# One attention block with a dequantised gate on eight cores: separate gate tables, weights folded into copies, rotations from PSUM, new instruction orders

## The chip, the cores and the metric

The kernel runs on all 8 cores of one Trainium2 chip. The metric is the device time in microseconds of the slowest core, lower is better. Before the change it is 156.72 us, the median of two runs (156.66 and 156.77).

## The reference

x is 1024 x 512 in fp32. Its rows are normalised, go through a low-rank attention with 32 heads, and the result is multiplied by a gate, a dequantised linear layer with SiLU:

```python
xn = layernorm(x)
q  = (rms_norm(xn @ wq_a.T) * q_norm_w) @ wq_b.T        # latent 192 -> 32 heads x (128 + 64)
q_pe = rope(q[..., 128:])
kv = xn @ wkv_a.T                                        # 64 latent + 64 rotary columns
kv_up = (rms_norm(kv[..., :64]) * kv_norm_w) @ wkv_b.T   # 32 heads x (128 keys + 128 values)
k_pe = rope(kv[..., 64:])
scores = (q_nope @ k_nope.T + q_pe @ k_pe.T) * scale     # causal mask, softmax
s = (probs @ v) @ wo.T
W = (W_q - zeros) * scales * scale2 * mask               # 512 x 512, zeros and scales per 16 columns
out = x + s * silu(xn @ W.T + bias)
```

## The kernel before

**Tiling.** Core c owns rows c, c+8, ... of x (128 rows) and computes all heads for them. All cores read all of x for the keys. The keys stay in latent form: key row t is 64 normalised latents and 64 rotated columns (`k_rows`), and each head's key weights are multiplied into its query weights (`query_weights(j)`, 8 packs of 4 heads, loaded as `pack`). So one 128-column key serves all heads, and the values are the same 64 latents (`v_parts`). fp32 products are made of a rounded high part and a remainder, three matmuls per product: a pair of instructions, a copy on ScalarE and a subtraction on VectorE, makes the two parts of each operand.

**Stages.** *Opening:* `row_transposes(0..3)` turn four 128-row tiles of x on TensorE, ScalarE copies them to `x_t` (`rows_taken`); tiles 4 to 7 come already turned from HBM (`load_x_t`). `own_transposes` and `own_products` give the query latents, `key_weight_transposes` the key weights, `key_product(i)` the keys of tile i; VectorE takes the row statistics of all eight tiles (`key_statistics(i)`, from `x_rows`, which lie in the two `wo_raw` buffers). `query_weights(j)`, `queries(j)` and `query_transposes(j)` give the queries of pack j; GpSimd rotates those of packs 2, 4, 6 (`POOL_ROWS`), VectorE those of 0, 1, 3, 5, 7 (`query_rows`). *Units:* 32 units, one for 8 heads and 16 query rows with (g+1) x 128 keys: `scores(u)`, `masked_scores(u)` on VectorE, `softmax_exp(u)` on ScalarE, `prob_transposes(u)`, `prob_parts(u)` and `prob_rests(u)`, `weighted_latents(u)`, `attended_rows(u)`. `output_weights(q)` multiplies the value weights into wo, 8 times in between, from `wo_raw`. *Gate:* `dequantise(k)` on GpSimd, `mask_numbers(k)` on ScalarE and `zero_off(k)` on VectorE make W for `gate_product`, whose tables also lie in `wo_raw` before wo does. *End:* `output_product`, `last_products`, then `gated_sum` and `gated_columns` on VectorE and two stores.

**What sets the order.** Each engine's calls are written out by hand at the end of its block, and each engine takes them strictly in that order; semaphores join them. `BANK_USES` says which of six PSUM banks each product uses and after which other one. All loads are issued by SP, one after the other (lines 431 to 436); `load_pack(j)` for j >= 3 first waits until pack j-3 is used, and everything behind it waits too. `gate_in` counts the four gate loads.

The three calls that the change rearranges most, as they stand before:

```python
def queries_taken(j):        # ScalarE, line 687
    act.wait_ge(qp_ready, j + 1)
    ...
    act.copy(q_row[j % 2][:, :, :], bank_of("q", j)...).then_inc(qp_taken, 1)
def query_rows(j):           # VectorE, lines 948 to 951, from q_row in SBUF
    dve.wait_ge(qp_taken, j + 1)
    ...
```

## Time and profile before

| | |
|---|---|
| median of two runs | 156.72 us (156.66, 156.77) |
| the profiled execution | 156.25 us |
| its span on the slowest core (core 2) | 154.5 us |
| spans of the eight cores | 144.2, 141.7, 154.5, 154.2, 154.1, 154.3, 154.1, 153.9 us |
| busy on core 2: TensorE, VectorE, ScalarE, GpSimd | 146.0, 105.3, 98.1, 38.2 us |
| bytes read by one core | 25.30 MB |

The span runs from the first to the last instruction of a core. Each engine works through its own list; what it waits for stands in the profile as the idle time ahead of an instruction, with the one that released it. In the rows below PE is TensorE, PEld its weight loads, DVE VectorE, ACT ScalarE, POOL GpSimd, SPq the queue of SP. L553 is line 553 of the kernel before. PEclk is the clock granted to TensorE as a share of 2.4 GHz.

### The profile page before, as it was taken

How to read it: one execution, taken by the hardware profiler on the slowest of the kernel's cores; microseconds unless marked ns; L12 is line 12 of the kernel's file. 1: busy time of each engine (PE TensorE's matmuls, PEld its weight loads, DVE VectorE, ACT ScalarE, POOL GpSimd, SP SyncE). 2: the span in 40 equal slices, each digit the busy share in tenths (PEclk: the TensorE clock that was granted, in tenths of full speed). 3: DMA queues.
4: the chain of work that ended last, by engine and by line, in shares of the span. 5: the costliest groups of instructions: out<-in, count | busy, mean ns of one | idle time of the engine just before them, and what ended most of it. 6: DMA issues, size and time to landing. Idle time of an engine off the chain costs nothing.

```text
span 154.5 us, 3458 instructions; the slowest of 8 cores (141.7 to 154.5 us)
## 1 busy us (share of the span) xinstructions
PE 146.0 (94%) x1256; PEld 113.7 (74%) x1256; DVE 105.3 (68%) x277; ACT 98.1 (63%) x252; POOL 38.2 (25%) x53
## 2 busy tenths in 40 slices
PE   6979789999999999999999999999999999999990
PEld 1579668987889789899897646877557657588880
DVE  0655659999968878989997758776736676523134
ACT  3255562479896998985885963778685486533500
POOL 4000493388734126667500000000000000020000
PEclk9999888888888888888888888888888888888886
DMA  5999999952989970000299477854589700000002
GB/s 151 195 319 313 328 309 377 297 200 36 293 243 326 322 284 2 0 4 0 33 279 257 126 229 196 241 179 129 183 272 248 224 6 0 2 0 4 0 0 68
DMA packets 6833, 25.78 MB, mean 167 GB/s; under 512 B 672, under 2 KB 1184, under 8 KB 5536
## 3 DMA queue, kind: packets, MB, share of 16 engines
q1 hardware_dynamic: 6816, 25.56, 55.2%
q8 instruction: 10, 0.16, 0.5%
q14 instruction: 7, 0.06, 0.1%
HBM read 25.30 MB, written 0.26 MB: 165 GB/s over the span
## 4 chain that ended last, share of the span: by engine, by line
PE 78%; DMA 9%; SPq 4%; DVE 4%; issue 2%; ACT 1%; ACTq 0%; DVEq 0%
PE ps_t L553 13%; DMA pack<-q_pack 9%; PE ps_gap L493 6%; PE ps_y L493 5%; PE ps_long L442 5%; PE ps_long L443 4%; PE ps_long L444 4%; PE ps_pv L569 4%; PE ps_pv L573 3%; PE ps_pv L570 3%; PE ps_gap L500 3%; PE ps_y L442 3%; PE ps_y L444 2%; PE ps_y L443 2%; PE ps_long L585 2%; PE ps_short L442 2%
## 5 line engine op out<-in xcount | busy, mean ns | idle before, releaser
L900 DVE TENSOR_TENSOR pt_lo_long<-ps_t,pt_hi_long 128x512 f16<-128x512 f32 (+3 forms) x32 | 17.3, 582 | 5.7 <-ACT pt_hi_long L745 5.6
L745 ACT CAST pt_hi_long<-ps_t 128x512 f16<-128x512 f32 (+3 forms) x32 | 14.6, 509 | 5.9 <-PE ps_t L553 5.8
L885 DVE CUSTOM_DVE_ANT_0 sm_long<-ps_long,causal 128x1024 f32<-128x1024 f32 (+3 forms) x16 | 16.3, 1020 | 1.9 <-PE ps_long L444 1.5
L754 ACT ACTIVATE o_row<-ps_pv,row_rcp 128x64 f32<-128x64 f32 x32 | 10.1, 317 | 10.8 <-PE ps_pv L573 10.2
L553 PE MATMUL ps_t<-ident,p_long 128*128 128x128 f32 x104 | 16.6, 307 | 0.0
L734 ACT ACTIVATE p_long<-sm_long,row_min 128x1024 f32<-128x1024 f32 (+3 forms) x16 | 16.0, 1001 | 0.0
L1140 POOL TENSOR_TENSOR gate<-gate,rope_k 128x512 f32<-128x512 f32 x1 | 1.3, 1277 | 59.1 <-DVE gate L870 59.1
L553 PEld LDWEIGHTS ps_t<-ident,p_long 128*128 128x128 f32 x104 | 13.6, 156 | 0.5
L442 PE MATMUL ps_long<-k_hi,q_hi 128*128 128x512 f32 (+2 forms) x32 | 13.7, 427 | 0.0
L569 PEld LDWEIGHTS ps_pv<-v_parts,pt_hi_long 128*128 128x128 f16 x104 | 8.4, 103 | 6.1 <-issue 4.0
L443 PE MATMUL ps_long<-k_lo,q_hi 128*128 128x512 f32 (+2 forms) x32 | 12.3, 385 | 0.0
L444 PE MATMUL ps_long<-k_hi,q_lo 128*128 128x512 f32 (+2 forms) x32 | 12.3, 385 | 0.0
L900 DVE TENSOR_TENSOR pt_lo_short<-ps_t,pt_hi_short 128x512 f16<-128x512 f32 (+3 forms) x16 | 7.6, 487 | 6.8 <-ACT pt_hi_short L745 6.7
L569 PE MATMUL ps_pv<-v_parts,pt_hi_long 128*128 128x64 f16 x104 | 11.2, 202 | 0.0
L570 PE MATMUL ps_pv<-v_parts,pt_hi_long 128*128 128x64 f16 x104 | 11.1, 201 | 0.0
L1091 POOL TENSOR_TENSOR b_lo<-pack,b_hi 128x256 fp32r<-128x256 f32 x8 | 5.9, 738 | 18.2 <-ACT b_hi L711 17.8
L493 PE MATMUL ps_gap<-wo_raw 128*64 128x512 f32 x32 | 10.2, 724 | 0.0
L885 DVE CUSTOM_DVE_ANT_0 sm_short<-ps_short,causal 128x512 f32<-128x512 f32 (+3 forms) x16 | 7.8, 485 | 3.4 <-PE ps_short L444 3.3
L493 PE MATMUL ps_y<-wo_raw 128*64 128x512 f32 x32 | 9.8, 699 | 0.0
L745 ACT CAST pt_hi_short<-ps_t 128x512 f16<-128x512 f32 (+3 forms) x16 | 6.6, 427 | 4.9 <-PE ps_t L553 4.3
L734 ACT ACTIVATE p_short<-sm_short,row_min 128x512 f32<-128x512 f32 (+3 forms) x16 | 9.1, 569 | 0.4 <-DVE row_min L885 0.3
L585 PE MATMUL ps_long<-gate,x_t 128*128 128x128 f32 x64 | 9.2, 299 | 0.0
(284 smaller groups left out, 397.1 us busy)
## 6 DMA issues: line engine op xcount, KB each, us to landing
wo_raw<-wo_t SPq DMA_DIRECT2D x8, 1152.0 KB, 6.8
pack<-q_pack SPq DMA_DIRECT2D x8, 768.0 KB, 9.8
wo_raw<-x SPq DMA_DIRECT2D x8, 256.0 KB, 8.8
x_t<-x_cols SPq DMA_DIRECT2D x4, 256.0 KB, 13.8
wo_raw<-w_scale SPq DMA_DIRECT2D x1, 1024.0 KB, 11.2
wo_raw<-w_zero SPq DMA_DIRECT2D x1, 1024.0 KB, 13.8
x_t<-w_int SPq DMA_DIRECT2D x1, 1024.0 KB, 15.7
x_t<-w_mask SPq DMA_DIRECT2D x1, 1024.0 KB, 17.7
```

The source lines that it names most:

```text
L442: pe.matmul(dst, a_hi, w_hi, start=first, stop=False)
L443: pe.matmul(dst, a_hi, w_lo, start=False, stop=False)
L444: return pe.matmul(dst, a_lo, w_hi, start=False, stop=last)
L493: mm = pe.matmul(dst[rows, :], w[:, D:D + KL], w[:, 0:D], start=True, stop=True)
L553: mm = pe.transpose(ps_t[k % 2][:, (b % 4) * P:(b % 4 + 1) * P], probs[:, b * P:(b + 1) * P], ident[:, :])
L569: pe.matmul(ps_pv[:, 0:KL], hi[:, blk], v_parts[:, b, 0:KL], start=b == 0, stop=False)
L570: pe.matmul(ps_pv[:, 0:KL], hi[:, blk], v_parts[:, b, KL:2 * KL], start=False, stop=False)
L585: mm = pe.matmul(kv[i // 4][:, i % 4, :], x_t[:, i, k * P:(k + 1) * P], wkva_c[:, k, :], start=k == 0, stop=k == KT - 1)
L734: act.activation(probs[:, 0:width], masked[:, 0:width], ACT.Exp, scale=-1.0, bias=row_min[:, u:u + 1], accum_out=row_sum[:, u:u + 1]).then ...
L745: act.copy(hi[:, c * BANK:c * BANK + width], ps_t[k % 2][:, 0:width]).then_inc(pt_hi, 1)
L885: dve.tensor_tensor_reduce(masked[:, 0:width], ps[:, start:start + width], causal[:, S - width:S], -SCALE, -MASKED, ALU.add, ALU.min, row_ ...
L900: dve.tensor_tensor(lo[:, cols], ps_t[k % 2][:, 0:width], hi[:, cols], ALU.subtract).then_inc(pt_done, 1)
```

## The change

- **Gate tables.** `gate_scale` and `gate_zero` get buffers of their own (2 x 1 MB), so their loads no longer wait for the row statistics, and wo can be loaded into `wo_raw` before the gate is made. Taking the zeros off moves from VectorE (`zero_off`, removed) to GpSimd (`dequantise`, now three instructions for each of four slices), behind a new conversion on ScalarE (`weight_numbers`). `gate_rows` is loaded ahead of wo. The room comes from a smaller DMA scratch buffer.
- **Norm weights.** `kv_norm_w` is no longer multiplied into the key rows (`key_weights` on VectorE, removed). It is a scale per partition in the copies of the turned keys (`keys_taken`, `key_rests`) and of the turned attended latents (`attended_columns`, `attended_column_rests`), which become an activation with a scale and a `scalar_tensor_tensor`.
- **Row norm of the queries.** The query latents leave without their 1/rms; `queries_taken` applies it as a scale, and the rotary tables are multiplied by it once (`query_row_scales`).
- **Rotations.** For packs 0, 1, 3, 5, 7 VectorE reads the rotary columns from PSUM, ScalarE copies only the other 64 of 128, and waits until VectorE has read (`turn_ready`). The key tables have half the columns (128 KB per half, not 256), and GpSimd's last step becomes a subtraction and an addition over half the columns each.
- **Loads.** The key weights, the query weights and the own tables (256, 384 and 161 KB) are issued by ScalarE at its start. SP's order is new.
- **Orders.** The lists of TensorE, ScalarE, VectorE and GpSimd and `BANK_USES` are new. `own_transposes` and `key_weight_transposes` now come first, all four `row_transposes` come ahead of `key_product(0)`, and `key_product(4)`, `key_product(5)` and `key_transposes(0)` move up.

```diff
 BANK_USES = [
-    [("qt", 1), ("w", 4), ("qt", 3), ("q", 5), ("q", 6), ("turn", 2), ("w", 7), ...
+    [("w", 1), ("w", 2), ("qt", 1), ("q", 4), ("w", 5), ("q", 5), ("turn", 0), ...
...
-    gate_scale, gate_zero = [w[:, :, 0:D] for w in wo_raw]
+    gate_scale, gate_zero = [sb(name, [P, KT, D]) for name in ("gate_scale", "gate_zero")]
...
         def load_wo(q):
-            if q < 2:
-                sp.wait_ge(deq_done, KT)
+            if q == 0:
+                sp.wait_ge(k_stats, NT)
+            elif q == 1:
+                sp.wait_ge(k_stats, NT // 2)
+                sp.wait_ge(x_turned, NT // 2)
...
-        load_own(); load_x(0); load_key_weights(); load_x(1); load_x(2); load_query_weights(); load_own_tables(); load_x(3)
-        load_pack(0); load_x(4); load_pack(1); load_key_rope(0); load_pack(2); load_x_t(4); load_x_t(5); load_x(5)
...
+        load_own(); load_x(0); load_x(1); load_x(2); load_x(3); load_pack(0); load_x_t(4); load_key_rope(0); load_x_t(5)
+        load_x_t(6); load_own_mask(); load_pack(1); load_pack(2); load_x(4); load_x_t(7); load_x(5); load_x(6); load_pack(3)
+        load_x(7); load_pack(4); load_key_rope(1); load_pack(5); load_pack(6); load_pack(7); load_wo(1); load_gate_tables()
+        load_gate_zeros(); load_gate_weights(); load_gate_mask(); load_gate_rows(); load_wo(0); load_wo(2); load_wo(3)
...
     def _(act):
+        def load_key_weights():
+            act.dma_start(wkva[:, :], wkv_a).then_inc(wkva_in, 16)
...
         def queries_taken(j):
+            if j not in POOL_ROWS:
+                act.wait_ge(turn_ready, 2 * rows_before(j) + 2)
+            cols = slice(0, HW if j in POOL_ROWS else KL)
+            act.activation(q_row[j % 2][:, :, cols], bank_of("q", j)...[:, :, cols],
+                           ACT.Copy, scale=own_rms[:, :]).then_inc(qp_taken, 1)
...
+        def weight_numbers(k):
+            act.copy(w_gate[:, k, :], w_gate_int[:, k, :]).then_inc(weights_ready, 1)
...
-            rope = q_row[j % 2][:, :, KL:HW]
+            rope = bank_of("q", j)[:, :].rearrange("p (h c) -> p h c", h=QUAD)[:, :, KL:HW]
...
+            pool.wait_ge(weights_ready, k + 1)
+            pool.tensor_tensor(w_gate[:, k, :], w_gate[:, k, :], gate_zero[:, k, :], ALU.subtract).then_inc(zero_taken, 1)
             pool.wait_ge(zero_taken, k + 1)
             pool.tensor_tensor(w_gate[:, k, :], w_gate[:, k, :], gate_scale[:, k, :], ALU.mult).then_inc(scaled, 1)
```

TensorE's opening, from its first data to the last key product ahead of the first pack, before the change. `wo_raw1` holds x tiles 0 to 3 (L592 turns one), `p_short0` the own rows, `sm_short0` the key weights, `sm_long0` the query weights; L585 with x8 is two key products.

```order
L592 MATMUL ps_long<-ident,wo_raw1 128x128 x4
L621 MATMUL ps_short<-ident,p_short0 128x128 x4
L592 MATMUL ps_t1<-ident,wo_raw1 128x128 x4
L592 MATMUL ps_t0<-ident,wo_raw1 128x128 x4
L628 MATMUL ps_y<-ident,sm_short0 128x128 x4
L636 MATMUL ps_pv<-sm_long0,own_t 128x192 x4
L585 MATMUL ps_long<-gate,x_t 128x128 x8
L592 MATMUL ps_long<-ident,wo_raw1 128x128 x4
L604 MATMUL ps_short<-ident,qn 128x128 x2
L585 MATMUL ps_long<-gate,x_t 128x128 x8
```

The same place after the change:

```order
L618 MATMUL ps_short<-ident,p_short0 128x128 x4
L625 MATMUL ps_y<-ident,sm_short0 128x128 x4
L589 MATMUL ps_long<-ident,wo_raw1 128x128 x4
L589 MATMUL ps_t1<-ident,wo_raw1 128x128 x4
L633 MATMUL ps_pv<-sm_long0,own_t 128x192 x4
L589 MATMUL ps_t0<-ident,wo_raw1 128x128 x4
L589 MATMUL ps_long<-ident,wo_raw1 128x128 x4
L582 MATMUL ps_long<-gate,x_t 128x128 x16
L601 MATMUL ps_short<-ident,p_long1 128x128 x2
```

The fourth x tile stood between the second and the third key product and now stands ahead of all four.

TensorE from the first pack to the second query product, before. L456 and L461 are `query_weights`, L472 to L477 `queries`, L585 x4 one key product.

```order
L461 MATMUL ps_t0<-pack0 64x64 x4
L456 MATMUL ps_y<-pack1 64x64 x8
L461 MATMUL ps_y<-pack1 64x64 x4
L472 MATMUL ps_t1<-b_hi0,qn_hi 128x512
L473 MATMUL ps_t1<-b_lo0,qn_hi 128x512
L474 MATMUL ps_t1<-b_hi0,qn_lo 128x512
L476 MATMUL ps_t1<-b_hi0,qn_hi 128x512
L477 MATMUL ps_t1<-b_hi0,qn_lo 128x512
L456 MATMUL ps_t0<-pack2 64x64 x8
L461 MATMUL ps_t0<-pack2 64x64 x4
L585 MATMUL ps_long<-gate,x_t 128x128 x4
```

And after, where L595 is `key_transposes(0)`:

```order
L458 MATMUL ps_t0<-pack0 64x64 x4
L582 MATMUL ps_long<-gate,x_t 128x128 x8
L453 MATMUL ps_gap<-pack1 64x64 x8
L458 MATMUL ps_gap<-pack1 64x64 x4
L469 MATMUL ps_t1<-b_hi0,qn_hi 128x512
L470 MATMUL ps_t1<-b_lo0,qn_hi 128x512
L471 MATMUL ps_t1<-b_hi0,qn_lo 128x512
L473 MATMUL ps_t1<-b_hi0,qn_hi 128x512
L474 MATMUL ps_t1<-b_hi0,qn_lo 128x512
L595 MATMUL ps_short<-ident,sm_long1 128x128 x4
L453 MATMUL ps_gap<-pack2 64x64 x8
L458 MATMUL ps_gap<-pack2 64x64 x4
```

Two key products stand ahead of pack 1 and the key transposes ahead of pack 2; before, nothing did.

ScalarE around the first query copies, before (L687 is `queries_taken`, L711 to L719 the high parts of a pack, L807 `keys_taken`):

```order
L711 CAST b_hi<-pack 128x8x64
L687 COPY q_row<-ps_t 128x512
L717 CAST b_hi<-ps_t 128x4x64
L719 CAST b_hi<-ps_t 64x2x64 x2
L687 COPY q_row<-ps_t 128x512
L807 CAST k_hi<-ps_short 128x512
L687 COPY q_row<-ps_t 128x512
```

And after, where L698 is `queries_taken`:

```order
L723 CAST b_hi<-pack 128x8x64
L729 CAST b_hi<-ps_gap 128x4x64
L731 CAST b_hi<-ps_gap 64x2x64 x2
L698 ACTIVATE q_row<-ps_t,own_rms 128x4x64
L827 ACTIVATE k_hi<-ps_short,rows_own 128x512
L704 CAST q_hi<-ps_t 128x4x8x16
L698 ACTIVATE q_row<-ps_y,own_rms 128x4x64
L698 ACTIVATE q_row<-ps_t,own_rms 128x512
```

The first query copy moved behind the high parts of pack 2. The two with 128x4x64 wait for VectorE's reads; the third, for GpSimd's pack 2, does not.

## Rows read from the trace of the kernel before

**Rows 1.** Spans and mean granted clocks of cores and dies

```profile
core 0: 144.2 us, clock 0.996
...
core 2: 154.5 us, clock 0.826
...
die 1 (median of its cores): 154.1 us, clock 0.828
```

**Rows 2.** Core 2's stretches: length; busy PE, PEld, DVE, ACT, POOL (instructions); PEclk; DMA share; GB/s

```profile
6.00:22.00 16.00, 13.34 (x147) 11.69 (x145) 9.14 (x27) 8.40 (x23) 4.26 (x6) 0.91 1.00 311
22.00:150.00 128.00, 127.51 (x1101) 99.94 (x1098) 92.37 (x242) 87.89 (x227) 32.38 (x39) 0.81 0.51 154
```

**Rows 3.** The same for core 0, whose last matmul starts at 139.9 us

```profile
22.00:139.00 117.00, 110.87 (x1100) 86.04 (x1096) 91.07 (x241) 87.07 (x228) 32.49 (x39) 1.00 0.51 168
```

**Rows 4.** TensorE's opening on core 2: start, us, idle before and releaser

```profile
8.64 1.09 PE L592 MATMUL ps_t<-ident,wo_raw 128*128 128x128 f32 x8 [1.05 <-DMA wo_raw<-x]
...
10.14 1.54 PE L636 MATMUL ps_pv<-sm_long,own_t 128*128 128x192 f32 x8
11.52 1.95 PE L585 MATMUL ps_long<-gate,x_t 128*128 128x128 f32 x16
13.30 0.60 PE L592 MATMUL ps_long<-ident,wo_raw 128*128 128x128 f32 x4
...
18.35 0.77 PE L456 MATMUL ps_y<-pack 128*64 128x64 f32 x16 [1.07 <-DMA pack<-q_pack]
...
21.46 0.77 PE L456 MATMUL ps_t<-pack 128*64 128x64 f32 x16 [0.54 <-DMA pack<-q_pack]
```

**Rows 5.** VectorE meets x tile 3, core 2

```profile
12.10 0.69 DVE L955 BATCH_NORM_STATS2 o_row<-wo_raw 128x6 f32<-128x512 f32 x1 [2.19 <-DMA wo_raw<-x]
```

**Rows 6.** SP's issues of the opening, core 2

```profile
1.66 0.42 SPq L381 DMA_DIRECT2D sm_short<-wkv_a  x1
...
3.07 0.43 SPq L384 DMA_DIRECT2D sm_long<-wqa_t  x1
3.54 0.43 SPq L387 DMA_DIRECT2D rows_own<-own_tables  x1
4.02 0.67 SPq L396 DMA_DIRECT2D wo_raw<-x  x1
```

**Rows 7.** ScalarE's table load and first own statistic, core 2

```profile
0.74 1.28 ACT L764 ACT_TABLE_LOAD   x1 [0.74 <-PEq L1213]
...
4.59 0.29 ACT L768 ACTIVATE own_rstd<-own_mv,ln_eps 128x1 f32<-128x1 f32 x1 [2.36 <-DVE own_mv L922]
```

**Rows 8.** Stretches of the opening, core 2 (columns as in rows 2)

```profile
4.00:8.00 4.00, 3.59 (x28) 2.10 (x24) 2.52 (x8) 1.10 (x3) 0.00 (x0) 1.00 0.99 207
...
16.00:20.00 4.00, 2.93 (x54) 2.50 (x53) 2.62 (x9) 2.72 (x10) 1.81 (x4) 0.81 1.00 323
```

**Rows 9.** Single operations on core 2: duration min/median/max in ns

```profile
L916 DVE TENSOR_TENSOR x_t<-x_t,wo_raw x4: 679/686/1239, 62.0 to 71.6; 128x512 f32<-128x512 int32 x4
L760 ACT CAST x_t<-x_t x4: 608/615/652, 62.7 to 73.6; 128x512 f32<-128x512 int32 x4
L1112 POOL TENSOR_TENSOR x_t<-x_t,wo_raw x4: 1275/1284/1289, 62.8 to 72.9; 128x512 f32<-128x512 f32 x4
...
L948 DVE TENSOR_TENSOR turn_a<-q_row,rows_own x5: 414/425/536, 22.6 to 78.2; 128x256 f32<-128x256 f32 x5
...
L949 DVE TENSOR_TENSOR turn_b<-q_row,rows_own x5: 410/418/943, 23.1 to 78.5; 128x256 f32<-128x256 f32 x5
```

**Rows 10.** ScalarE and TensorE ahead of the gate product, core 2

```profile
125.03 1.06 ACT L745 CAST pt_hi_long<-ps_t 128x512 f16<-128x512 f32 x2
...
127.11 0.32 ACT L754 ACTIVATE o_row<-ps_pv,row_rcp 128x64 f32<-128x64 f32 x1
...
129.62 4.38 PE L500 MATMUL ps_gap<-x_t,own_t 128*128 128x512 f32 x8
```

**Rows 11.** The end on VectorE, core 2

```profile
149.15 0.69 DVE L1029 TENSOR_TENSOR p_short<-ps_y,gate 128x512 f32<-128x512 f32 x1 [5.72 <-PE ps_y L444]
```

328 lines of the change are left out of this document (171 added, 157 removed), and 19 rows, old and new, of the table BANK_USES.

## The prediction

> **What bounds the kernel now.** I read the spans of the cores first. Core 0 needs 144.2 us at a granted clock of 0.996, core 2 needs 154.5 us at 0.826, and die 1 stands with core 2 [rows 1]. So the metric is the time of the cores with the low clock, and core 2 is the one to read. Next the busy time by stretch on that core: between 22 and 150 us TensorE is busy 127.51 of 128.00 us at a granted clock of 0.81, while VectorE is busy 92.37 and ScalarE 87.89 us [rows 2]. The reader is to see that nothing but TensorE counts there: 0.49 us is all that any wait costs in five sixths of the span. On core 0, with its full clock, the same stretch still has 6.13 us of idle TensorE (117.00 less 110.87) [rows 3], but that core is 10 us ahead and decides nothing. That leaves the opening: between 6 and 22 us TensorE is busy 13.34 of 16.00 us [rows 2], so 2.66 us are idle, and three waits make it up, in order of time: 1.05 us for an x tile, 1.07 us for pack 1 and 0.54 us for pack 2 [rows 4]. All three are waits for DMA. Last the end: from the last full product at 149.15 us VectorE sets the pace with the sums and the store [rows 11], and the change leaves those instructions as they are.
>
> The total that scheduling can give back on core 2 is therefore 2.66 + 0.49 = 3.15 us, 2.0% of the time. The matmuls themselves stay the same in number and shape.
>
> **The change part by part.**
>
> *Packs 1 and 2 (a gain).* Ahead of pack 1 TensorE now has two more key products, ahead of pack 2 also the key transposes. A pair of key products takes 1.95 us at the full clock [rows 4]; at 0.81 that is 2.4 us, an estimate from that row. Pack 1 comes later in the byte stream: it now has three turned x tiles and a mask ahead of it (3 x 0.262 + 0.066 MB) but no x tile 4 and a 0.13 MB rotary table, so it is 0.69 MB further back. At 323 GB/s [rows 8] that is 2.1 us: it lands at about 20.4 in place of 18.3 us. Pack 2 is 0.43 MB further back, 1.3 us, so at 22.8 in place of 21.4 us. TensorE, followed by durations of the trace, reaches pack 1 at about 20.3 and pack 2 at 23.2 us. So the first wait shrinks from 1.07 to about 0.1 us and the second goes. Gain 1.07 + 0.54 - 0.1 = 1.5 us. What is late next is pack 1 itself, with no spare time.
>
> *x tile 3 ahead of the key products (a loss).* VectorE, with 2.19 us of idle ahead, starts on tile 3 at 12.10 us, so that is when it lands [rows 5]. Before, TensorE turned it only at 13.30 and had begun the key products at 11.52 us [rows 4]; now all of them stand behind it. Loss 12.10 - 11.52 = 0.6 us. The total of bytes up to tile 3 is the same (2.13 MB now, 2.16 before), so I leave its landing where it is. The 1.05 us wait for tile 1 is part of this: own rows and key weights now go first, but whatever it saves is waited for again at tile 3.
>
> *Loads issued by ScalarE.* Three issues of 0.42 to 0.43 us leave SP's queue [rows 6], so SP is up to 1.3 us further after x tile 3. But the DMA engines are already 0.99 busy between 4 and 8 us, at 207 GB/s [rows 8], so an earlier issue queues longer. I take 0; bounds are -0.5 us (the mean of the stretch before 4 us could rise) and +0.9 us (see the second rival). ScalarE's table load slides by the same 1.3 us, from 0.74 to about 2.1 us, and with its 1.28 us it ends before the own statistics want it at 4.59 us [rows 7].
>
> *Gate.* VectorE loses four L916 of 0.69 us, ScalarE gains four conversions like L760 of 0.62 us, GpSimd four like L1112 of 1.28 us [rows 9]. I cost all at nothing: ScalarE has 40 us idle in 128, GpSimd 96 [rows 2]. The cover that can go is in the last slice: `mask_numbers(3)` now stands behind `attended_rows(26)`. ScalarE ends L745 at 126.09, then 0.32 + 0.62 us for the two, then 1.28 us on GpSimd: 128.3 us, and the gate product starts at 129.62 us [rows 9, 10]. Spare time 1.3 us; every further us of delay is one on TensorE.
>
> *Wo, tables, weights.* wo now loads while units run; TensorE's waits for it before are within the 0.49 us of idle time [rows 2], so 0. The two multiplications of the key rows, the shorter query copies and the rotations from PSUM shorten chains of VectorE and ScalarE that TensorE waits for nowhere after 22 us. Of the 0.49 us there I take 0.2 us as gone; bounds -0.5 and +0.5 us, for a new order can open as many small gaps as it closes.
>
> *The new wait.* `queries_taken(j)` for five packs now waits for two reads of VectorE (L948 and L949, 0.42 us each at the median [rows 9]). Behind it on ScalarE stand exponentials and high parts, and TensorE waits for those. I take 0, since ScalarE is idle 31% of the stretch; the high end is the last rival.
>
> Sum against the profiled execution of 156.25 us (span 154.5 and 1.75 around it): -1.5 + 0.6 - 0.2 = -1.1, so 155.1 us. The median of the two runs is 0.47 us above that execution, so the forecast is 156.72 - 1.1 = 155.6 us.
>
> **The rivals.**
>
> *More is recovered.* The x tiles land earlier since SP issues them sooner, and the loss of 0.6 us goes too: all but 0.5 us of the opening's idle time is filled. That is -2.2 - 0.4 = -2.6 us, 154.1 us. For it: x tile 3 is issued at 4.02 us before and, three issues sooner, at about 2.7 now [rows 6]. Against: the engines' share of 0.99.
>
> *The change doesn't do what it says: nothing is gained.* The three loads of ScalarE (0.82 MB) compete with x tiles 1 to 3 instead of standing among them. If the two queues share evenly, 0.5 MB more has passed before x tile 1 is there; at 207 GB/s that is 2.5 us, so tile 1 lands near 11.1 us, and own products and two turns (1.38 + 0.6 + 0.6 us [rows 4]) follow it, to 13.6 us in place of the 12.7 that I reckon with. That costs 0.9 us of the 1.1: 156.5 us. The Trainium skill (DMA: Bandwidth & Descriptors, section "Issuing engines are not separate DMA queues") says that DMAs started by different engines run on the same 16 DMA engines and interleave, and that starting them from several engines saves only the sequencer's time. The share of 0.99 before the change agrees; by that rule this rival holds.
>
> *The clock.* The low clock is not there at once: core 2 has 1.00 between 4 and 8 us and 0.81 from 16 us on [rows 8]. If all cores were granted what core 0 has, the time would be 144.2 + 1.75 = 146 us. Against: six of eight cores hold 0.81 to the end, and the work of TensorE is the same.
>
> *Slower: ScalarE held by VectorE.* If VectorE is always behind when a query copy comes up, each of the five holds ScalarE for 0.42 + 0.42 us at least, and up to 0.54 + 0.94 us [rows 9]: 4.2 to 7.4 us. It decides from the point where ScalarE's idle time beside a unit is used up. On core 2 its 40 us of idle take it up; if none did, the time would be 156.7 - 1.1 + 5 = 160.6 us. The Trainium skill (SBUF — State Buffer, section "SBUF: two separate sides") says that a VectorE operation with two SBUF inputs is blocked for the whole of a GpSimd operation that reads SBUF. The 943 ns of L949 against its 410 agree with that; read from PSUM these two would have one SBUF input, so by the rule the short price of 4.2 us is the right one.
>
> **How the numbers follow.** Forecast (the opening's pack waits go, tile 3 costs some): 0.56. More recovered: 0.12, of which 0.04 beyond 3.1 us. Nothing gained: 0.23. Clock: 0.03. ScalarE held: 0.06, of which 0.05 beyond 2%. Two per cent, 3.1 us, is about what a measurement of this kernel can tell from no change. Faster by over 2%: 0.04 + 0.03 = 0.07. Slower: 0.05. Within: 0.88. The range takes in "more recovered" at 154.1 us and "nothing gained" with the open +0.5 us of new gaps: 153.9 to 157.1 us.
>
> **What the profile after would show.** Right: TensorE idle between 6 and 22 us falls from 2.66 to about 1.5 us, with an x tile as the longest wait and packs 1 and 2 below 0.3 us; the stretch to the last product stays at over 99% busy with a granted clock of 0.81; the own-table and key-weight loads appear on ScalarE's queue. Wrong if: TensorE waits for x tile 1 until 11 us (nothing gained); ScalarE's idle ahead of L698 is put down to VectorE and TensorE shows idle time behind it (slower); the gate product waits for GpSimd; or core 2 is granted another clock.

## The result and the profile after

The changed kernel takes 143.22 us (median of 11 runs) against 156.73 us of the kernel before (median of 10): a ratio of 0.9135, interval 0.9096 to 0.9175. The forecast was 155.6 us with a range of 153.9 to 157.1, so the time lies far outside it.

Both kernels can run with all cores at the full granted clock or with one or more pairs of cores near 0.82; the ratio of 0.9135 sets 10 runs of the kernel before, all at the times of the low clock (156.35 us and more), against runs of the changed kernel of which 1 in 12 was low, while the experiments below compare runs at the full clock alone and give beside each ratio how many runs fell.

The page of the profiled execution of after (142.41 us), its spans and its stretches on core 6, the slowest; the columns are those of [rows 1] and [rows 2]:

```profile
span 140.6 us, 3466 instructions; the slowest of 8 cores (138.6 to 140.6 us)
...
PE 130.2 (93%) x1256; PEld 100.1 (71%) x1256; DVE 100.9 (72%) x272; ACT 100.3 (71%) x256; POOL 43.5 (31%) x59
```

```profile
core 0: 138.6 us, clock 0.994
...
core 2: 140.1 us, clock 0.997
...
core 6: 140.6 us, clock 0.999
...
die 0 (median of its cores): 139.4 us, clock 0.999
die 1 (median of its cores): 139.2 us, clock 0.997
```

```profile
6.00:22.00 16.00, 13.08 (x143) 12.03 (x141) 9.74 (x29) 7.50 (x19) 3.88 (x7) 1.00 0.98 310
22.00:136.20 114.20, 112.28 (x1103) 86.31 (x1102) 89.07 (x239) 91.28 (x235) 38.07 (x44) 1.00 0.50 170
```

The reader is to see two things. First, every core now has what only cores 0 and 1 had before [rows 1]: a mean granted clock of 0.99 to 1.00. Second, at that clock TensorE idles 114.20 - 112.28 = 1.92 us in the long stretch, where core 0 of before idled 6.13 [rows 3]. The profiled core 6 is 154.5 - 140.6 = 13.9 us shorter than core 2 before; core 0 before, at the full clock, was already 10.3 us shorter than core 2. So some 10 us are the clock and 3.6 us the schedule in these two executions (the medians below say 2 us).

TensorE's opening on core 6 (start, us, what it does, idle before and releaser), to set beside [rows 4]:

```profile
8.43 0.66 PE L618 MATMUL ps_short<-ident,p_short 128*128 128x128 f32 x4 [1.21 <-DVE p_short L948]
...
10.22 0.66 PE L589 MATMUL ps_t<-ident,wo_raw 128*128 128x128 f32 x4 [0.27 <-DMA wo_raw<-x]
10.71 1.47 PE L633 MATMUL ps_pv<-sm_long,own_t 128*128 128x192 f32 x8
12.02 0.60 PE L589 MATMUL ps_t<-ident,wo_raw 128*128 128x128 f32 x4
12.45 0.60 PE L589 MATMUL ps_long<-ident,wo_raw 128*128 128x128 f32 x4
12.89 3.74 PE L582 MATMUL ps_long<-gate,x_t 128*128 128x128 f32 x32
...
21.12 0.69 PE L453 MATMUL ps_gap<-pack 128*64 128x64 f32 x16 [1.44 <-DMA pack<-q_pack]
...
24.00 0.69 PE L453 MATMUL ps_gap<-pack 128*64 128x64 f32 x16 [0.15 <-DVE b_hi L935]
```

L589 turns x tiles, L582 is the key products, all four in one stretch, L453 starts a pack. The waits did not go, they moved: 1.21 us for the own rows, 0.27 for a tile, 1.44 for pack 1. TensorE is busy 13.08 us of the 16, so 2.92 us are idle, against 13.03 busy on core 0 and 13.34 on core 2 of before (at its lower clock).

Why the own rows are late is on VectorE:

```profile
6.04 0.69 DVE L940 BATCH_NORM_STATS2 own_stat<-own 128x6 f32<-128x512 f32 x1 [6.04 <-DMA own<-x_own]
...
6.86 0.66 DVE L953 BATCH_NORM_STATS2 wkva_stat<-sm_short 128x6 f32<-128x512 f32 x1
```

They land at 6.04 us on this core (5.08 on core 0), though SP still issues them first, and the key weights, which ScalarE now issues beside them, are there as well. VectorE also takes the key weights' statistics before it normalises the own rows (at 7.83 us, 1.79 us behind the landing; before it was 1.47 us). In the kernel before, the first of these instructions starts at 3.65 us on core 2:

```profile
3.65 0.69 DVE L920 BATCH_NORM_STATS2 own_stat<-own 128x6 f32<-128x512 f32 x1 [3.65 <-DMA own<-x_own]
```

### The profile page after: what moved, and what is told of

It is laid out like the page before. It is cut to its first block, busy times and chain, and to the rows that moved or that the text cites. A ratio compares the mean times of both kernels' runs of the same rounds, so it can differ in the third digit from the quotient of the medians.

```text
span 140.6 us, 3466 instructions; the slowest of 8 cores (138.6 to 140.6 us)
## 1 busy us (share of the span) xinstructions
PE 130.2 (93%) x1256; PEld 100.1 (71%) x1256; DVE 100.9 (72%) x272; ACT 100.3 (71%) x256; POOL 43.5 (31%) x59
## 4 chain that ended last, share of the span: by engine, by line
PE 66%; DMA 14%; DVE 9%; SPq 5%; issue 2%; ACT 2%; ACTq 0%; DVEq 0%
PE ps_t L550 11%; DMA pack<-q_pack 9%; PE ps_gap L490 5%; DMA wo_raw<-wo_t 5%; PE ps_y L490 4%; PE ps_long L439 4%; PE ps_long L441 4%; PE ps_long L440 4%; PE ps_pv L566 3%; PE ps_pv L570 3%; PE ps_pv L567 3%; PE ps_y L439 3%; PE ps_gap L497 2%; PE ps_y L441 2%; PE ps_short L439 2%
## 5 line engine op out<-in xcount | busy, mean ns | idle before, releaser
L550 PE MATMUL ps_t<-ident,p_long 128*128 128x128 f32 x104 | 14.2, 275 | 0.0
L439 PE MATMUL ps_long<-k_hi,q_hi 128*128 128x512 f32 (+2 forms) x32 | 12.3, 384 | 0.0
L550 PEld LDWEIGHTS ps_t<-ident,p_long 128*128 128x128 f32 x104 | 11.7, 140 | 0.6
L1132 POOL TENSOR_TENSOR x_t<-x_t,gate_zero 128x512 f32<-128x512 f32 x4 | 5.1, 1281 | 21.3 <-ACT x_t L773 21.3
L440 PE MATMUL ps_long<-k_lo,q_hi 128*128 128x512 f32 (+2 forms) x32 | 11.2, 351 | 0.0
L566 PE MATMUL ps_pv<-v_parts,pt_hi_long 128*128 128x64 f16 x104 | 10.1, 193 | 0.0
L567 PE MATMUL ps_pv<-v_parts,pt_hi_long 128*128 128x64 f16 x104 | 10.1, 193 | 0.0
L1137 POOL TENSOR_TENSOR x_t<-x_t 128x512 f32<-128x512 f32 x4 | 5.1, 1281 | 15.6 <-ACT x_t L778 15.5
L490 PE MATMUL ps_gap<-wo_raw 128*64 128x512 f32 x32 | 8.6, 617 | 0.7 <-DMA wo_raw<-wo_t 0.6
L490 PE MATMUL ps_y<-wo_raw 128*64 128x512 f32 x32 | 8.3, 592 | 0.0
L582 PE MATMUL ps_long<-gate,x_t 128*128 128x128 f32 x64 | 8.0, 278 | 0.0
## 6 DMA issues: line engine op xcount, KB each, us to landing
gate_scale<-w_scale SPq DMA_DIRECT2D x1, 1024.0 KB, 13.9
```

What stands on the lines that cost most here:

```text
L439: pe.matmul(dst, a_hi, w_hi, start=first, stop=False)
L440: pe.matmul(dst, a_hi, w_lo, start=False, stop=False)
L490: mm = pe.matmul(dst[rows, :], w[:, D:D + KL], w[:, 0:D], start=True, stop=True)
L550: mm = pe.transpose(ps_t[k % 2][:, (b % 4) * P:(b % 4 + 1) * P], probs[:, b * P:(b + 1) * P], ident[:, :])
L566: pe.matmul(ps_pv[:, 0:KL], hi[:, blk], v_parts[:, b, 0:KL], start=b == 0, stop=False)
L567: pe.matmul(ps_pv[:, 0:KL], hi[:, blk], v_parts[:, b, KL:2 * KL], start=False, stop=False)
```

## The experiments

Each kernel was run in turn with the kernel before, in groups that share one chip. "Low" counts runs in which cores were granted 0.82 or so; the times given are medians at the full clock.

| group | before: low of all | before, full clock |
|---|---|---|
| the first comparison | 10 of 10 over 156.3 us | none |
| a_loads, b_actloads, a_pe, b_pe | 5 of 9 | 145.5 us |
| b_head, b_tail, b_open, after_again | 12 of 28 | 145.1 us |
| b_qn_late, b_x3_early, b_open2, a_pack1 | 16 of 23 | 146.2 us |
| after_third, a_x3_late, a_unfold, a_pack1_again | 0 of 20 | 145.0 us |
| a_x3_late_again, b_x3_early_again | 2 of 17 | 145.0 us |

The kernel before thus runs in 145 us too, when its clock holds. A low run costs it 11 to 13 us. It is always whole pairs of cores (0 and 1, 2 and 3, ...) that are low, from one pair to three in a run; the cores beside them keep 0.91 to 1.00.

### Which part keeps the clock: loads or TensorE's opening

**a_loads**: the changed kernel with SP issuing all loads, in the order of before up to the packs; wo and the gate tables keep the changed order.

```diff
-        load_key_weights(); load_query_weights(); load_own_tables(); root_loaded(); ...        # ScalarE
+        root_loaded(); ...
-        load_own(); load_x(0); load_x(1); load_x(2); load_x(3); load_pack(0); load_x_t(4); ...  # SP
+        load_own(); load_x(0); load_key_weights(); load_x(1); load_x(2); load_query_weights(); ...
```

> The changed kernel with the loads issued as before (all by SP, in the order before; only wo(1) ahead of the gate tables as changed). Theory 'loads': the granted clock falls to 0.81 on most cores because of when the first loads arrive; with the old loads the time is back near 155 us and at least six cores show a clock near 0.83. Rival 'TensorE's order' (the opening with the own rows and the key weights first keeps the clock): the clock stays at 0.99 to 1.00 on all cores and the time is 142 to 145 us, longer than the change only by a wait for packs of up to 2 us. Rival 'neither' (it lies in what comes after the opening, or in chance): as the second, and a_pe keeps the clock too.

Measured: 148.12 us, 0 of 4 low, ratio 1.0196 (1.0160 to 1.0232). TensorE on core 6, and two stretches of it (columns as in [rows 2]):

```profile
8.34 0.66 PE L628 MATMUL ps_short<-ident,p_short 128*128 128x128 f32 x4 [1.78 <-DVE p_short L949]
...
21.41 1.16 PE L592 MATMUL ps_long<-gate,x_t 128*128 128x128 f32 x8 [3.85 <-DMA x_t<-x_cols]
23.41 2.07 PE L592 MATMUL ps_long<-gate,x_t 128*128 128x128 f32 x8 [0.84 <-DMA x_t<-x_cols]
```

```profile
24.00:26.00 2.00, 2.00 (x17) 1.78 (x18) 0.00 (x0) 0.00 (x0) 0.00 (x0) 0.50 0.95 331
6.00:30.00 24.00, 17.33 (x152) 15.31 (x151) 10.51 (x32) 8.18 (x22) 5.41 (x8) 0.86 0.94 304
```

The same stretch on core 6 of the changed kernel:

```profile
6.00:30.00 24.00, 20.84 (x209) 17.90 (x209) 16.64 (x46) 13.45 (x33) 7.55 (x12) 1.00 0.99 316
```

No core comes near 0.82 without the new loads, in four runs, so the hold does not seem to be theirs. The orders of the changed kernel want x tiles 4 and 5 ahead of packs 1 and 2; with the old loads TensorE waits 3.85 and 0.84 us for them. The changed kernel has waits of its own there, so what is added between 6 and 30 us is 20.84 - 17.33 = 3.5 us of idle time. Behind the long wait the clock is at 0.50, the lower of TensorE's two levels (1.2 GHz), and a key product (x8) takes 2.07 us instead of 1.16: TensorE's busy time is 132.6 us, against 130.2 in the changed kernel. Idle time and lower clock together make the 6.0 us between the spans of these two cores (146.6 and 140.6); the medians, on different chips, are 148.12 and 143.2 us.

**b_actloads**: the kernel before with the three loads issued by ScalarE, nothing else.

```diff
-        load_own(); load_x(0); load_key_weights(); load_x(1); load_x(2); load_query_weights(); load_own_tables(); load_x(3)
+        load_own(); load_x(0); load_x(1); load_x(2); load_x(3)
...
+        load_key_weights(); load_query_weights(); load_own_tables(); root_loaded(); own_deviations(); ...  # ScalarE
```

> The kernel before with the loads of key weights, query weights and own tables issued by ScalarE, all else as before. Theory 'loads': the granted clock stays at 0.99 to 1.00 on all cores and the time is 142 to 146 us. Rival 'TensorE's order' or 'neither': clocks near 0.83 on most cores, 155 to 157 us.

Measured: 146.8 us, 3 of 7 low, ratio 1.0088 (1.0054 to 1.0122). Alone, issuing from ScalarE costs 1.2 us; 3 low of 7 beside 5 of 9 show no effect on the clock.

**a_pe** and **b_pe** exchange only TensorE's opening. The first is the changed kernel with the old one, the second the kernel before with the new one:

```diff
-        warm_up(2, 4); row_transposes(0); own_transposes(); row_transposes(1); row_transposes(2); key_weight_transposes()
-        own_products(); key_product(0); key_product(1); row_transposes(3); query_latent_transposes(); key_product(2)
-        key_product(3); query_weights(0)
+        warm_up(2, 4); own_transposes(); key_weight_transposes(); row_transposes(0); row_transposes(1); own_products()
+        row_transposes(2); row_transposes(3); key_product(0); key_product(1); key_product(2); key_product(3)
+        query_latent_transposes(); query_weights(0)
```

> The changed kernel with TensorE's opening in the order before (up to the fourth key product), all else as changed. Theory 'loads': clock 0.99 to 1.00, 142 to 145 us. Rival 'TensorE's order': clocks near 0.83 on most cores, 154 to 157 us. Rival 'neither': clock 0.99 to 1.00, as 'loads'.

> The kernel before with TensorE's opening in the new order (own rows, key weights, all four x tiles, then four key products), all else as before. Theory 'loads': clocks near 0.83 on most cores, 155 to 158 us. Rival 'TensorE's order': clock 0.99 to 1.00 on all cores, 142 to 146 us. Rival 'neither': as 'loads'.

Measured: a_pe 3 of 5 low, 144.7 us; b_pe 0 of 4 low, 146.8 us, ratio 1.0100 (1.0067 to 1.0133). The clock goes with TensorE's order, in both directions, on few runs. In the old kernel that order costs 1.3 us. Only two runs of a_pe were at the full clock, so its 144.7 us is a rough figure.

**b_head** and **b_tail** are the kernel before with one half of that order each: own rows and key weights turned first, or x tile 3 first and the key products in one stretch.

```diff
-        warm_up(2, 4); row_transposes(0); own_transposes(); row_transposes(1); row_transposes(2); key_weight_transposes()
+        warm_up(2, 4); own_transposes(); key_weight_transposes(); row_transposes(0); row_transposes(1); row_transposes(2)   # b_head
...
-        own_products(); key_product(0); key_product(1); row_transposes(3); query_latent_transposes(); key_product(2)
-        key_product(3); query_weights(0)
+        own_products(); row_transposes(3); key_product(0); key_product(1); key_product(2); key_product(3)                 # b_tail
+        query_latent_transposes(); query_weights(0)
```

> Kernel before, with only the first half of TensorE's new opening: the transposes of the core's own rows and of the key weights ahead of those of x tiles 0 to 2; the key products stand as before (0 and 1, then x tile 3's and the query latents' transposes, then 2 and 3). Theory A (what TensorE does up to 10 us, and how long it stands still there, decides whether the clock falls): no run falls to 0.81, all are near 146 us. Theory B (the four key products in one stretch decide): the same mix as the kernel before on this chip, near half of the runs at 156 to 157 us with two or more cores at 0.82 and the others near 145.5. Theory C (the fall is chance, whatever the order): a mix too, so B and C are told apart by the next run.

> Kernel before, with only the second half of TensorE's new opening: x tile 3's transposes ahead of the key products, these four in one stretch, the query latents' transposes behind them. Theory A: the mix of the kernel before, near half of the runs at 156 to 157 us. Theory B: every run keeps the clock, 145 to 147 us. Theory C (chance): a mix in both.

Measured: b_head 8 of 12 low, ratio 0.9986 (0.9933 to 1.0038); b_tail 1 of 12 low, 146.2 us, ratio 1.0065 (1.0037 to 1.0093). The key products' half holds the clock; theory A falls, and chance (C) is hard to keep with 8 against 1 on one chip (at the rate of 12 in 28 of the kernel before, one low run or none in 12 would come up about once in 80 times).

**b_x3_early** and **b_qn_late** part that half again:

```diff
-        own_products(); key_product(0); key_product(1); row_transposes(3); query_latent_transposes(); key_product(2)
+        own_products(); row_transposes(3); key_product(0); key_product(1); query_latent_transposes(); key_product(2)    # b_x3_early
+        own_products(); key_product(0); key_product(1); row_transposes(3); key_product(2); key_product(3)               # b_qn_late
+        query_latent_transposes(); query_weights(0)
```

> Kernel before with one of the two moves inside TensorE's key products: the query latents' transposes go behind key product 3, x tile 3's transposes stay between products 1 and 2. Theory B (the four key products in one stretch keep the clock, shown so far by 1 low run of 16 against 27 of 49 where they are parted): they are still parted, by one group of four transposes, so a mix, 4 or more of 12 runs at 156 us. Rival B2 (the query latents' transposes between them are what lets the clock fall, or the split product that they make start sooner): at most 2 of 12 runs low. At full clock 145 to 146.5 us either way.

> Kernel before with the other of the two moves: x tile 3's transposes ahead of the key products; the query latents' transposes stay between products 1 and 2 and products 3 and 4. Theory B: parted still, a mix, 4 or more of 12 low. Rival B3 (x tile 3's place decides: TensorE stands or works elsewhere than in the stretch from 12 to 14 us): at most 2 of 12 low. B2 and B3 exclude each other; if neither run is low, either move alone is enough. At full clock 145 to 146.5 us.

(The first of these says 27 of 49; the runs give 25 of 49.) Measured beside 16 low of 23 of the kernel before: b_x3_early 2 of 12 low, ratio 1.0008 (0.9953 to 1.0062); b_qn_late 6 of 12 low, ratio 1.0009 (0.9981 to 1.0037). Theory B, one unbroken stretch of key products, falls: the products of b_x3_early are still parted. By its own count b_x3_early has most of the effect (2 of 12 or fewer, at a rate of 16 in 23, is not chance): one group of four transposes, 0.60 us of TensorE, and moving it costs nothing at the full clock. Whether the other move has a share is open: 6 of 12 can be told neither from 16 of 23 nor, with certainty, from 2 of 12.

**a_x3_late** (run twice) is the reverse: that group back between the products, in the changed kernel.

```diff
-        row_transposes(2); row_transposes(3); key_product(0); key_product(1); key_product(2); key_product(3)
+        row_transposes(2); key_product(0); key_product(1); row_transposes(3); key_product(2); key_product(3)
```

> The changed kernel with one group of four transposes put back where the kernel before has it: x tile 3's, between key products 1 and 2. Everything else is the changed kernel's. Theory B3 (that group's place decides whether the clock falls): 4 or more of 12 runs at 155 to 157 us with a pair of cores at 0.82. Rival B4 (it takes the whole new opening; one group alone does not bring the fall back): at most 2 of 12 low. At full clock 143 to 144.5 us.

> The kernel of a_x3_late once more, for the clock on another chip. If the kernel before falls here in a third of its runs or more, this run decides: theory B3 (the place of x tile 3's transposes) 4 or more of 12 low; rival B4 (the whole new opening, or the time of the products) at most 2 of 12 low. If the kernel before does not fall, it says nothing on the clock. At full clock 0.98 to 0.99 of the kernel before (142 to 143 us).

> The kernel of b_x3_early once more. Where the kernel before falls in a third of its runs or more: at most 2 of 12 low by theory B3; a mix like the kernel before's if the 2 of 12 were luck. At full clock 0.998 to 1.004 of the kernel before.

Measured: a_x3_late 142.23 us, 0 of 6 low, ratio 0.9831 (0.9789 to 0.9874); again 142.34 us, 0 of 6 low, ratio 0.9826 (0.9793 to 0.9858); b_x3_early again 0 of 12 low, ratio 1.0004 (0.9972 to 1.0035). On these two chips the kernel before fell in 0 of 20 and 2 of 17 runs, so none of the three says anything on the clock. What they do say: at the full clock this kernel was 0.7 us ahead of the changed one on the same chip (142.23 against 142.97), with intervals that overlap.

### What the change is worth at one clock

**after_again**, **after_third**: the changed kernel beside the kernel before on two more chips.

> The changed kernel itself, as it stands, on this chip and in these rounds, for the count of runs that keep the clock and for a comparison at full clock. Theory 'the change keeps the clock and saves 1 to 2 per cent besides': at least 9 of 10 runs within 142 to 144.5 us, the fast runs of before near 145.5. Rival 'the other chip made the difference' (the first comparison ran elsewhere): a mix like the kernel before's, near half of the runs at 156 us.

> The changed kernel itself, as the anchor of this group of runs: 142.4 to 144.2 us at full clock, at most 2 of some 11 runs at 155 us or more.

Measured: 143.15 us, 1 of 11 low, ratio 0.9879 (0.9836 to 0.9923); 142.97 us, 0 of 9 low, ratio 0.9877 (0.9838 to 0.9916). With the first comparison, in which 1 of 12 fell, 2 of 32 runs are low. At one clock the change is worth 1.2%.

It would be worth more if its slowest cores were like its others. In the 30 runs without a core near 0.82, 186 of the 240 core spans have a mean clock of 0.993 or more and a median of 139.2 us; the other 54, at 0.971 to 0.992, have 141.0 us, and in 26 of the 30 runs the slowest core, which sets the time, is one of these (in the kernel before in 18 of 62 runs). The profile of after_again shows how this comes about on one of them. On core 4 the own rows land at 6.10 us, TensorE waits 2.55 us for them, and the clock stands at 0.50 up to 14 us; on core 2 of the same execution they land at 4.21 us and the wait is 0.66 us. First core 4 with one of its stretches, then core 2:

```profile
8.49 1.12 PE L618 MATMUL ps_short<-ident,p_short 128*128 128x128 f32 x4 [2.55 <-DVE p_short L948]
...
11.96 2.77 PE L633 MATMUL ps_pv<-sm_long,own_t 128*128 128x192 f32 x8
```

```profile
12.00:14.00 2.00, 2.00 (x8) 2.00 (x8) 0.00 (x0) 1.07 (x2) 0.00 (x0) 0.50 0.93 314
```

```profile
6.60 0.66 PE L618 MATMUL ps_short<-ident,p_short 128*128 128x128 f32 x4 [0.66 <-DVE p_short L948]
...
9.76 1.47 PE L633 MATMUL ps_pv<-sm_long,own_t 128*128 128x192 f32 x8
```

Core 4 ends after 142.1 us, core 2 after 137.9 us. So the late own rows cost twice on that core, by the wait and by the lower level behind it.

**b_open**: the kernel before with the whole new opening (SP's and ScalarE's loads, TensorE's order, ScalarE's own rows first).

```diff
-        warm_up(2, 4); row_transposes(0); own_transposes(); row_transposes(1); row_transposes(2); key_weight_transposes()
+        warm_up(2, 4); own_transposes(); key_weight_transposes(); row_transposes(0); row_transposes(1); own_products()
-        load_own(); load_x(0); load_key_weights(); load_x(1); load_x(2); load_query_weights(); load_own_tables(); load_x(3)
-        load_pack(0); load_x(4); load_pack(1); load_key_rope(0); load_pack(2); ...
+        load_own(); load_x(0); load_x(1); load_x(2); load_x(3); load_pack(0); load_x_t(4); load_key_rope(0); load_x_t(5)
+        load_x_t(6); load_own_mask(); load_pack(1); load_pack(2); load_x(4); ...
```

> Kernel before with the changed kernel's opening: the key weights, query weights and own tables issued by ScalarE, SyncE's order of loads up to the gate tables, TensorE's order to the fourth key product, and ScalarE's own rows first. The gate, the norm weights, the row norm, the rotations, and every order behind 20 us stay as they were. Theory 'the clock is the opening's': no run falls (over 8 of 10 at full clock). At full clock, theory 'the opening earns the rest too': 142.5 to 144 us; rival 'the rest of the change earns it' (fewer DVE operations, copies that scale, the later orders): 145 to 147 us, no better than the kernel before at full clock (145.5).

Measured: 152.8 us, 4 of 8 low, ratio 1.0514 (1.0445 to 1.0584). VectorE on core 5:

```profile
16.87 0.20 DVE L988 COPY qn<-qn 128x64 f32<-128x64 f32 x1
24.27 0.69 DVE L954 BATCH_NORM_STATS2 o_row<-wo_raw 128x6 f32<-128x512 f32 x1 [7.20 <-DMA wo_raw<-x]
```

It stands still for 7.20 us at x tile 4's statistics, a tile that the new order loads late, with the query weights behind it; TensorE then waits 5.31 us, and the clock is at 0.50 between 24 and 30 us. This kernel also has the products in one stretch and x tile 3's group ahead of them, and yet 4 low runs: the new order of TensorE's opening alone does not keep the clock.

**b_open2** mends it.

```diff
-        key_statistics(3); key_variances(0); query_latents(); key_statistics(4); key_sums(0); ...
-        ... query_rows(1); key_rests(0); key_statistics(5)
+        key_statistics(3); key_variances(0); query_latents(); key_sums(0); ...
+        ... query_rows(1); key_rests(0); key_statistics(4); key_statistics(5)
```

> The opening of b_open, mended where it stood still: there VectorE waited 7.2 us for x tile 4, which the new order of loads brings late, with everything of the first query weights behind it. Here x tile 4's statistics stand behind the second query rows on VectorE, as in the changed kernel. Gate, norms, row norm, rotations and all later orders are those of before. Theory 'the opening earns the 2 us that the change has at full clock': 142.5 to 144 us at full clock. Rival 'the rest of the change earns them': 145 to 147 us. Clock: by theory B (key products in one stretch) at most 2 of 12 runs low; b_open, which had the stretch too, was low in 4 of 8, so rival D (the stop of 5 us behind the opening, and the clock coming back from 1.2 GHz, is a second place to fall) expects few here as well, and rival C2 (the loads by ScalarE undo what the stretch does) expects a mix.

Measured: 148.75 us, 0 of 6 low, ratio 1.0171 (1.0118 to 1.0224). So the opening alone costs 1.7%. It is not the loads from ScalarE that let the clock of b_open fall, for they are here too and no run fell, where the kernel before fell in 16 of 23. What b_open has besides is the stop of 5.31 us; whether its low runs fell there is not known, as only a run at the full clock was traced. In its long stretch, on core 5, TensorE idles about as much as on core 0 of before (117.00 - 111.57 = 5.43 us):

```profile
22.00:139.00 117.00, 111.57 (x1099) 86.50 (x1100) 94.02 (x250) 88.52 (x232) 34.66 (x42) 0.99 0.51 170
```

**a_unfold**: VectorE's removed work put back into the changed kernel, orders and loads kept. The maximum of the key latents with themselves stands for the product with the norm weights.

```diff
-            rope = bank_of("q", j)[:, :].rearrange("p (h c) -> p h c", h=QUAD)[:, :, KL:HW]
-            dve.wait_ge(qp_ready, j + 1)
+            rope = q_row[j % 2][:, :, KL:HW]
+            dve.wait_ge(qp_taken, j + 1)
...
+            dve.tensor_tensor(latents, latents, latents, ALU.max).then_inc(k_rows_ready, 1)
...
+            dve.tensor_tensor(w_gate[:, k, :], w_gate_int[:, k, :], gate_zero[:, k, :], ALU.subtract).then_inc(zero_taken, 1)
```

> The changed kernel with the work that it took off VectorE put back, every order and load kept: the rotated columns are read from the rows that ScalarE copied instead of from PSUM, one more pass of VectorE over the scaled key latents in each half (a maximum of the latents with themselves, in place of the product with the norm weights), and the four subtractions of the gate's zeros on VectorE instead of a copy on ScalarE and a subtraction on GpSimd. Theory 'the folds earn what the change has at full clock': 145 to 148 us. Rival 'the later orders earn it and VectorE has the room' (busy 101 of 141 us): 143 to 144.5 us, within 0.5% of the changed kernel. The clock should stay in both (at most 2 of 12 low).

Measured: 157.47 us, 0 of 6 low, ratio 1.0841 (1.0777 to 1.0905, from the four faster runs). VectorE's busy time rose by only 4.4 us (105.3 against 100.9). The largest new wait of VectorE is in one group; out<-in, count, busy and mean ns, then the idle time ahead of it on core 1:

```profile
L970 DVE TENSOR_TENSOR turn_a<-q_row,rows_own 128x256 f32<-128x256 f32 x5 | 2.1, 426 | 9.8 <-issue 7.2 <-ACT q_row L696 2.6
```

The same group in the changed kernel, core 6, two of its tiles:

```profile
L971 DVE TENSOR_TENSOR turn_a<-ps_y,row_tables 128x256 f32<-128x256 f32 x2 | 0.8, 424 | 0.1
L971 DVE TENSOR_TENSOR turn_a<-ps_gap,row_tables 128x256 f32<-128x256 f32 x2 | 0.8, 422 | 0.3 <-issue 0.3
```

For pack 5, the copy on ScalarE and the rotation on VectorE:

```profile
56.85 1.18 ACT L745 ACTIVATE p_long<-sm_long,row_min 128x1024 f32<-128x1024 f32 x1
...
58.00 0.70 ACT L696 ACTIVATE q_row<-ps_gap,own_rms 128x512 f32<-128x512 f32 x1
```

```profile
58.79 0.42 DVE L970 TENSOR_TENSOR turn_a<-q_row,rows_own 128x256 f32<-128x256 f32 x1 [2.84 <-issue]
```

Read from the copied rows, five rotations make VectorE wait 9.8 us. The view names no releaser here, but the rotation starts 0.09 us after the copy ends, and that copy stands behind an exponential on ScalarE; TensorE waits in turn for masked scores, once for 2.51 us. The subtractions of the zeros wait for nothing. Over the span of 155.9 us on this core TensorE is busy 134.6 us, against 130.2 of 140.6 on core 6 of the changed kernel: 10.9 us more idle time, and 4.4 us more busy time, for the clock goes down behind some of the waits (0.83 in the mean between 60 and 70 us and again between 80 and 90 us). The time was beyond what either theory expected. So the fold's worth is hardly the instructions saved; most of it is, by these rows, a wait between two engines that is gone, with orders built on that. It is not shown by an experiment of its own: the three pieces were put back together, and how much each adds was not separated.

### Are the opening's waits time?

**a_pack1** (run twice): pack 1 issued earlier, own rows normalised ahead of the key weights' statistics.

```diff
-        ... load_x_t(4); load_key_rope(0); load_x_t(5)
-        load_x_t(6); load_own_mask(); load_pack(1); load_pack(2); ...
+        ... load_x_t(4); load_key_rope(0); load_pack(1)
+        load_x_t(5); load_x_t(6); load_own_mask(); load_pack(2); ...
-        own_statistics(); key_weight_statistics(); own_rows_normalised(); ...
+        own_statistics(); own_rows_normalised(); key_weight_statistics(); ...
```

> The changed kernel with two of its waits attacked: pack 1 is issued ahead of x tiles 5 and 6 of the transposed half (TensorE waited 1.44 us for it at 21.12), and VectorE normalises the own rows ahead of the key weights' statistics (TensorE waited 1.21 us at 8.43, 0.75 of it behind those statistics). Theory 'TensorE's waits in the opening are time': 141.2 to 142.8 us at full clock against 143.3 of the changed kernel. Rival 'the next transfer is late instead' (the transposed x tiles and packs come at the rate of the DMA queue, 310 GB/s and full from 8 to 30 us): 143 to 144 us. For the clock: if its stops protect it, more than 2 of 12 runs fall to 155 us or more.

> The kernel of a_pack1 beside the changed kernel on one chip. If the earlier pack 1 and the earlier own rows are worth something: 0.5 to 1% below after_third at full clock (142 to 143 us). If the next transfer is late instead: within 0.4% of it.

Measured: 144.1 us, 0 of 6 low, ratio 0.9851 (0.9789 to 0.9912); again 143.59 us, 1 of 12 low, ratio 0.9915 (0.9880 to 0.9951), where after_third had 142.97. Nothing is gained. TensorE on core 5, which ends after 139.1 us:

```profile
9.84 0.66 PE L589 MATMUL ps_t<-ident,wo_raw 128*128 128x128 f32 x4 [1.34 <-DMA wo_raw<-x]
...
18.79 1.16 PE L582 MATMUL ps_long<-gate,x_t 128*128 128x128 f32 x8 [0.39 <-DMA x_t<-x_cols]
...
23.25 0.69 PE L453 MATMUL ps_gap<-pack 128*64 128x64 f32 x16 [0.65 <-DMA pack<-q_pack]
```

The two waits of 1.21 and 1.44 us became waits of 1.34, 0.39 and 0.65 us for the transfers behind. The DMA engines have no spare time there (share 0.98 between 6 and 22 us). The slowest core of this execution is another, core 4 with 142.7 us. There the own rows still land at 6.14 us, TensorE waits 1.79 us for them and 0.68 us for the key weights, and the clock is at 0.50 from 10 to 14 us. So on the core that sets the time the own rows were not made early.

## Why the prediction was wrong, point by point

**"What bounds the kernel now".** The failed step. I read 0.826 on six cores as a property of this work on these cores, from one profiled execution, and concluded that "nothing but TensorE counts there" and that the total to win was 3.15 us. The same page showed two cores at 0.996 doing the same work in 144.2 us [rows 1]. The runs show the kernel before without a core near 0.82 in 62 of 97 runs elsewhere, near 145 us. Of the 13.5 us between 156.73 and 143.22 some 11.5 are the clock and 2.0 the schedule. The case that came nearest, **"The clock"** at 146 us, had a chance of 0.03; its counter-argument ("the work of TensorE is the same") was no argument, since the order of the work was what changed.

**Core 0 "decides nothing".** With the clock back, cores like it set the time. Its 6.13 us of idle TensorE [rows 3] were nearer to the room for scheduling than the 0.49 of core 2; on core 6 after, 1.92 us are left. That core 0 was slow among its kind, though: core 1, at 0.995 too and done after 141.7 us, idles 3.84 us.

```profile
22.00:136.00 114.00, 110.16 (x1101) 85.88 (x1102) 91.01 (x240) 87.06 (x228) 32.30 (x38) 1.00 0.50 173
```

So 1.9 to 4.2 us of the idle time went, and the medians at one clock give 2.0 us.

**"Packs 1 and 2 (a gain)", -1.5 us.** Did not come: TensorE's idle time between 6 and 22 us is 2.92 us, not the 1.5 that I expected to see. Pack 1 was expected to make TensorE wait 0.1 us and did so for 1.44 at 21.12 us; my 20.4 us for its landing was 0.7 too early. Pack 2 was right in its order of size: TensorE arrives at 24.00, after 0.15 us for VectorE. Most of the stretch's idle time stays, because the bytes set it: in a_pack1, with pack 1 issued earlier, the waits moved to the transfers behind it.

**"x tile 3 ahead of the key products (a loss)", +0.6 us.** TensorE waited for tile 3 not at all. The products still began at 12.89 instead of 11.52 us, 1.4 us later: tile 3's turn (0.44 us of it) now stands ahead of them, and 1.48 us of waits for the own rows and a tile where there were 1.05. That makes 0.87 us of it; the rest I cannot account for. In the kernel before, b_x3_early puts the price of the move at zero (1.0008), and b_tail that of both moves at 0.65%.

**"Loads issued by ScalarE", 0 us.** The mechanism named in the rival "nothing is gained" is there, but it hit the own rows (6.04 us), not x tile 1, and where it hits hardest the lower level of the clock comes behind the wait (after_again, core 4, the slowest of its execution). The term had no place for that. By itself it costs 0.9% (b_actloads). Under the new orders the changed loads are worth some 4.9 us (a_loads, on another chip), probably by SP's reordering for the greater part, as the waits that came were for turned x tiles. I had costed the parts one by one, each against the old order of all the others.

**"Gate", 0 us.** Right: the gate product starts behind no wait.

```profile
118.21 3.65 PE L497 MATMUL ps_gap<-x_t,own_t 128*128 128x512 f32 x8
```

**"Wo, tables, weights", -0.2 us.** Mis-sized, for the same reason as above: at 0.81 TensorE hides these waits (0.49 us idle of 128), at 1.00 they are what is left.

**"The new wait", 0 us, and its rival of 160.6 us.** Right: ScalarE waits for VectorE's rotations 0.28 us once.

```profile
37.54 0.48 ACT L698 ACTIVATE q_row<-ps_y,own_rms 128x256 f32<-128x256 f32 x1 [0.28 <-DVE turn_b L972]
```

I looked only at the wait that was added. The one that was taken away, VectorE's for ScalarE's copy, is worth more (a_unfold).

**What stays open.** Why the place of one group of transposes matters to the clock. b_x3_early shows it on one chip, in one direction; b_open had the new order and fell in 4 of 8 runs; the reverse test met chips on which the kernel before hardly fell. Of low runs only the kernel before has a trace. In it all six low cores lose their clock between 14 and 15 us, with the second pair of key products, the one behind x tile 3's group, begun at 13.65 to 14.24 us; but cores 0 and 1 begin the same work at 15.03 and 13.86 us and keep theirs. That the changed kernel holds its clock where the kernel before does not is shown by counts: 1 low run of 12 against 10 of 10 in the first comparison, and 1 of 11 against 12 of 28 on the chip of after_again.

## What to carry to other kernels

If cores of one execution differ in granted clock, the faster ones show a second state of the same kernel: forecast both, and give the chance of a change between them a real weight. Compare at one clock to judge a schedule, and count the low runs beside it. Within the full clock look at the slowest core: a wait of 2.5 us in the opening was followed by the lower level, and the two cost that core some 4 us. Orders, loads and folds of a tuned kernel are fitted to one another: undone singly, parts of this change cost from 1% (a_pe) to 10% (a_unfold), except x tile 3's place, which gained 0.5% when undone (a_x3_late), and added singly none gained anything, although together they save 1.2%.

## What the hardware showed

- **The low clock is neither certain nor a matter of a whole die.** On core 2 of before the granted clock is 1.00 between 12 and 14 us, with TensorE busy throughout, then 0.95 and 0.81 in the next two microseconds. The other five low cores fall in the same microsecond (0.85 to 0.94 between 14 and 15 us, 0.81 behind it). Three stretches of core 2, then one of core 6:

```profile
12.00:14.00 2.00, 2.00 (x19) 1.81 (x18) 1.64 (x8) 0.49 (x4) 0.00 (x0) 1.00 0.93 270
14.00:15.00 1.00, 1.00 (x10) 1.00 (x10) 0.00 (x0) 1.00 (x3) 0.00 (x0) 0.95 1.14 399
15.00:16.00 1.00, 1.00 (x9) 1.00 (x9) 0.69 (x1) 0.31 (x1) 0.60 (x1) 0.81 0.94 281
```

```profile
14.00:15.00 1.00, 1.00 (x11) 1.00 (x10) 0.25 (x1) 0.83 (x3) 0.00 (x0) 0.85 0.97 311
```

  The Trainium skill (TensorE: Matmul & The Clock Gate, section "Seeing it yourself") says that a current limit takes a whole die to 13/16 of the clock once three of its cores run dense matmuls. The level of 0.81 agrees. The rest does not here: all eight cores of the changed kernel, with TensorE busy 93% of the span, have 0.97 to 1.00 in 30 of 32 runs, and in low runs pairs such as 6 and 7 fall alone.
- **Chips differ.** The same kernel fell in 16 of 23 runs on one and in 0 of 20 on another.
- **The lower of TensorE's two levels (1.2 GHz, a granted clock of 0.50) shows up as well**, behind waits, as in after_again and a_loads above, and it passes. In b_tail on core 4 the granted clock is 0.57 and 0.58 in the two stretches after one in which TensorE was busy 0.92 of 2.00 us:

```profile
18.00:20.00 2.00, 0.92 (x24) 0.81 (x24) 1.95 (x6) 1.33 (x6) 1.83 (x4) 1.00 1.03 278
20.00:22.00 2.00, 1.48 (x4) 1.22 (x5) 1.89 (x7) 0.71 (x3) 1.84 (x3) 0.57 0.99 328
22.00:24.00 2.00, 2.00 (x27) 1.35 (x25) 0.05 (x1) 0.89 (x2) 0.93 (x3) 0.58 0.97 319
```
